# Summing pairs of weight products by an accumulating DMA ahead of TensorE's transposes

## Chip, cores and metric

One of the eight cores of a Trainium2 chip runs the kernel. The metric is the device time of the whole kernel in microseconds (us); lower is better.

## What is computed

The reference is one layer of a small language model in float32 for 2 x 2048 tokens of width 512: a lookup in a table of 168 softmax rows, a Mamba block (in_proj, causal convolution of four taps, SiLU, x_proj, softplus step sizes, a state scan over time with 16 states for each of 1024 channels, gate, out_proj), and a feed-forward block whose weights are given by indices. The changed lines serve that last part:

```python
def _ghost_linear(x, idx, lut):
    w = lut[idx]
    return jnp.einsum('bsh,oh->bso', x, w)
gate = _ghost_linear(x, gate_idx, lut)
up = _ghost_linear(x, up_idx, lut)
h = jax.nn.silu(gate) * up
return _ghost_linear(h, down_idx, lut)
```

`lut` has 16 values and the three index matrices (1376 x 512 twice, 512 x 1376) hold numbers from 0 to 15.

## The kernel before, in words

Five engines run programs of their own and meet at semaphores. A first stage, about 450 us, does all that comes before the scan; a second stage, the rest, runs the scan over 16 time chunks with out_proj and the feed-forward block beside it. The change lies in the first stage.

**Convolution steps.** The 4096 tokens are 8 chunks of 512 (TA), the 1024 channels 8 tiles of 128 (ET): 64 steps (STEPS). In step s TensorE gathers the in_proj rows by a one-hot matmul (`gather`, L778, two steps ahead), ScalarE copies them and applies the first tap (`first_tap`, L954), VectorE adds the three other taps (L1246), ScalarE applies SiLU (L974), TensorE multiplies by x_proj (`x_proj`, L793). GpSimd moves three halo columns of each step for the next chunk (`move_halo`, L608; a copy, L614, or a memset, L612, where a sequence ends) as soon as the step's last tap is done. Once a chunk the step sizes follow: a row is spread over PSUM (L809), ScalarE does Abs and Relu for eight tiles (L1008, L1010), later Exp and Ln (`soft_part`, L1013), VectorE adds the two parts (`add_soft_part`, L1232, instruction on L1237) and SP stores them to DRAM (`store_dt`, L474). ScalarE writes the next chunk's Abs and Relu only when that store has landed (L1007).

**Weight products.** The looked-up weights are built in SBUF as 33 tiles of 128 x 512, transposed. The first tile is made ahead; the other 32 in 16 pairs (WP), 128 x 1024 each. For each of the 16 values v VectorE writes one product, the pair's indices compared with v and multiplied by lut[v] (L1229, an int32 source, f32 out), into one of three buffers (`prod`, RING = 3). TensorE adds it into PSUM by eight transposes with the identity (`weight_item`, L764, matmul on L773). After 16 products ScalarE copies the pair to `ffw` (L990). The 256 products are dealt out over the steps by hand: four a step from step 8 (LEAD) on. On VectorE one follows the first tap, one the second and two the third (`conv`, L1239); on TensorE the four lie between the gather of step p + 2 and the x_proj of step p - 2 (L818 to L840). 56 steps carry four products; the last 32 products, in eight rounds after step 63, have no convolution beside them, only the last two x_proj, the last spread row and the softplus of the last chunks.

**SP's queue.** SP issues nearly all DMAs in one written order (L525 to L558). After the loop it loads the last pair of indices, then, ahead of the second stage, a tile of dt and u (`load_tile(0)`), rows of B and C, tile 1, and behind them come the remaining stores: u of chunk 7, dt of chunk 6, B and C of chunk 7, and, once all products are made, C again, B, and dt of chunk 7.

**GpSimd's queue.** After 56 halo moves GpSimd goes on to the second stage: dt times u (L656) and the scan's input (L691).

**Memory.** The words 0 to 3071 of the working region are used by the table's preparation at the start and, in the second stage, by tile 0, its product and the first scan input; they are idle in between.

Of the kernel before, what the change touches and what calls it, by code (L numbers as in the profile page):

```python
# [23 lines left out]
ALU = mybir.AluOpType  # L24
# [3 lines left out]
P = 128  # L28
# [20 lines left out]
LEAD = 8  # L49
RING = 3  # L50
TB = 256
NB = TOK // TB
# [146 lines left out]

def items_by(s):  # L200

    return min(WP * LUTN, max(0, 4 * (s + 1 - LEAD)))


def items_of(s):

    return range(items_by(s - 1), items_by(s))


def lm_tower_kernel(nc, ids_a, ids_b, table, norm_w, in_wT, conv_w, conv_b, xp_wT, dt_w, dt_b, a_log,  # L210
# [7 lines left out]
    with ExitStack() as ctx:  # L218
# [74 lines left out]
        rt = Region()  # L293
        xnt = rt.cut([DK, P + 3 * V1])
        stt = rt.cut([2, 16])
        bn = rt.cut([2, 6])
# [95 lines left out]
        widx_loaded = [sem(f"weight_index_loaded{j}") for j in range(2)]  # L392
        prod_ready = sem("weight_product_ready")
        prod_used = sem("weight_product_used")
        ffw_ready = sem("weight_tile_copied")
# [54 lines left out]
        def _(sp):  # L450
            def load_pair(j):
                if j >= 2:
                    sp.wait_ge(prod_ready, LUTN * (j - 1))
                sp.dma_start(widx_sb[j % 2].rearrange("p (a c) -> p a c", a=2),
                             widx[2 * j + 1:2 * j + 3, :, :].rearrange("a p c -> p a c")
                             ).then_inc(widx_loaded[j % 2], 16)
# [68 lines left out]
            for r in range(STEPS):  # L525
# [12 lines left out]
                if i > 1 and e == 2:  # L538
                    store_dt(i - 2)
            load_pair(WP - 1)  # L540
            load_tile(0)
            sp.wait_ge(gathered, STEPS)
# [9 lines left out]
            store_bc(NA - 1)  # L552
            sp.wait_ge(prod_ready, LUTN * WP)
            load_c(0, 2)
# [30 lines left out]
        def _(pool):  # L585
# [29 lines left out]

            for s in range(STEPS):
                if s < STEPS - ET:
                    move_halo(s)
# [58 lines left out]
            def scan_input(c, q):  # L677
                (e, g), pr = quad(q), q // QP
                at = QUADS * c + q
                pair = PAIRS * c + pr  # L680
                if q < QP and q % 2 == 0:
                    pool.wait_ge(b_loaded[g], 16 * (c + 1))
                if q % QP == 0:
                    if carries(c):
                        carry(c, pr)
                    pool.wait_ge(dtu_ready, pair + 1)
                if at >= ND:
                    pool.wait_ge(scanned, at - ND + 1)
                elif at == 1:
                    pool.wait_ge(prod_used, LUTN * WP)  # L690
                ins = nc.gpsimd.tensor_tensor(  # L691
                    dbu[at % ND], dtu[pair % 2][:, e % 2, :].rearrange("p (a t) -> p a t", a=1).broadcast_to(
                        [P, QN, TB]), b_rep[g], ALU.mult)
                if not carries(c):
                    ins.then_inc(dbu_ready, 1)
                    return
                ins.then_inc(dbu_product, 1)
                pool.wait_ge(head_ready, PAIRS * carry_chunk(c) + pr + 1)
                pool.wait_ge(dbu_product, QUADS * carry_chunk(c) + q + 1)
                n = NS * e + QN * g  # L700
                first = dbu[at % ND][:, :, 0:1]
                nc.gpsimd.tensor_tensor(  # L702
                    first, first, state[:, n:n + QN].rearrange("p (n a) -> p n a", a=1), ALU.add
                    ).then_inc(dbu_ready, 1)
# [20 lines left out]
        def _(pe):  # L725
# [37 lines left out]

            def weight_item(g):  # L764
                j, v = divmod(g, LUTN)
                if v == 0:
                    if j < 2:
                        pe.wait_ge(z_ready, (3, 4)[j])
                    else:
                        pe.wait_ge(ffw_ready, j)  # L770
                pe.wait_ge(prod_ready, g + 1)
                for c in range(2 * DK):
                    mm = nc.tensor.matmul(p_w[j % 2][:, P * c:P * c + P], prod[g % RING][:, P * c:P * c + P], ident[:],  # L773
                                          is_transpose=True, start=(v == 0 and c % DK == 0),
                                          stop=(v == LUTN - 1), skip_group_check=True)
                mm.then_inc(prod_used, 1)

# [40 lines left out]
            for p in range(STEPS + LEAD):  # L818
                if p + 2 < STEPS:
                    gather(p + 2)  # L820
                if p == 0:
                    in_proj_z(0, 0)
                elif p == 1:
                    in_proj_z(1, 0)
                elif p == 2:
                    first_tile()
                elif p == 3:
                    in_proj_z(0, 1)
                elif p == 4:
                    in_proj_z(1, 1)  # L830
                if p < STEPS:
                    for g in items_of(p):
                        weight_item(g)
                if 0 <= p - 2 < STEPS:
                    x_proj(p - 2)
                if p >= ET + 2 and (p - 2) % ET == 0:
                    spread_dt_row((p - 2) // ET - 1)
                if p >= STEPS:
                    for g in items_of(p):
                        weight_item(g)  # L840

# [87 lines left out]
        def _(act):  # L929
# [56 lines left out]
            def copy_weight_pair(j):  # L986
                act.wait_ge(prod_used, LUTN * (j + 1))
                if j == 4:
# [162 lines left out]
        def _(dve):  # L1151
# [69 lines left out]

            def weight_item(g):
                j, v = divmod(g, LUTN)
                if g < RING:
                    dve.wait_ge(one_used, 1)
                else:
                    dve.wait_ge(prod_used, g - RING + 1)
                dve.wait_ge(widx_loaded[j % 2], 16 * (j // 2 + 1))
                nc.vector.tensor_scalar(prod[g % RING], widx_sb[j % 2], float(v), lut_sb[:, v:v + 1], ALU.is_equal,  # L1229
                                        ALU.mult).then_inc(prod_ready, 1)  # L1230

# [6 lines left out]

            def conv(s, items):  # L1239
                i, e = divmod(s, ET)  # L1240
                dve.wait_ge(acc_ready, s + 1)
                if s >= 2:
                    dve.wait_ge(u_ready, s - 1)
                for m in (2, 1, 0):
# [4 lines left out]
                    if m:  # L1249
                        ins.then_inc(tap, 1)  # L1250
                        for g in items[2 - m:3 - m]:
                            weight_item(g)
                        dve.wait_ge(tap, 2 * s + 3 - m)
                    else:
                        ins.then_inc(conv_done, 1)
                for g in items[2:]:
                    weight_item(g)

# [9 lines left out]
            for s in range(STEPS):  # L1268
                i, e = divmod(s, ET)
                conv(s, items_of(s))  # L1270
                if s == 0:
# [5 lines left out]
            for s in range(STEPS, STEPS + LEAD):  # L1277
                if s == STEPS + 1:
                    add_soft_part(NA - 2)
                for g in items_of(s):  # L1280
                    weight_item(g)
            add_soft_part(NA - 1)
# [33 lines left out]
            def times_c(at):  # L1316
# [6 lines left out]
                elif at == 2:  # L1323
                    dve.wait_ge(prod_used, LUTN * WP)
                dve.wait_ge(scanned, at + 1)
# [58 lines left out]
```

## Time and profile before

| | |
|---|---|
| median of 3 runs | 2429.32 us (2427.45 to 2429.45) |
| profiled execution, its own time | 2427.11 us |
| its span, first to last instruction | 2425.3 us |
| busy: PE / DVE / ACT / POOL | 2178.5 / 2210.1 / 1640.4 / 1780.6 us |
| products, L1229 | 256, 189.7 us |
| transposes of products, L773 | 2048, 242.8 us |
| mean granted TensorE clock | 0.943 of full |

PE is TensorE, PEld its weight loads, DVE VectorE, ACT ScalarE, POOL GpSimd, SP the engine that issues most DMAs; SPq is its queue. Times in the trace count from the start of the span. Matmuls of one engine overlap, so that a group's busy time is less than its count times a mean. A row of the chain of waits names what the end of the program hung on at that time, merged over neighbours.

### The profile page before, as it was taken

How to read it: one execution, taken by the hardware profiler on the slowest of the kernel's cores; microseconds unless marked ns; L12 is line 12 of the kernel's file. 1: busy time of each engine (PE TensorE's matmuls, PEld its weight loads, DVE VectorE, ACT ScalarE, POOL GpSimd, SP SyncE). 2: the span in 40 equal slices, each digit the busy share in tenths (PEclk: the TensorE clock that was granted, in tenths of full speed). 3: DMA queues.
4: the chain of work that ended last, by engine and by line, in shares of the span. 5: the costliest groups of instructions: out<-in, count | busy, mean ns of one | idle time of the engine just before them, and what ended most of it. 6: DMA issues, size and time to landing. Idle time of an engine off the chain costs nothing.

```text
span 2425.3 us, 33906 instructions
## 1 busy us (share of the span) xinstructions
PE 2178.5 (90%) x11323; PEld 1588.1 (65%) x11352; DVE 2210.1 (91%) x1783; ACT 1640.4 (68%) x4349; POOL 1780.6 (73%) x1631
## 2 busy tenths in 40 slices
PE   7999998657989898998989898989898989898999
PEld 3666666545757585757576767676666666676756
DVE  6888888999999999999999999999999999999940
ACT  3767875756767676767676767676767776776632
POOL 0111110568899999999999989899999999999932
PEclk9999999656999999999999999999999999999999
DMA  4333335213122222222121213131313131313000
GB/s 150 109 128 109 108 115 185 87 42 89 47 84 70 72 71 71 85 61 92 52 92 48 100 45 105 36 105 35 105 35 105 36 113 38 107 40 100 23 14 13
DMA packets 90452, 189.15 MB, mean 78 GB/s; under 512 B 12206, under 2 KB 45614, under 8 KB 90278
## 3 DMA queue, kind: packets, MB, share of 16 engines
q1 hardware_dynamic: 76454, 153.44, 19.2%
q0 software_dynamic: 9216, 25.17, 4.6%
q10 hardware_dynamic: 4608, 8.39, 0.9%
q8 instruction: 89, 1.46, 0.3%
q14 instruction: 85, 0.70, 0.1%
HBM read 143.47 MB, written 43.50 MB: 77 GB/s over the span
## 4 chain that ended last, share of the span: by engine, by line
DVE 48%; issue 19%; PE 16%; POOL 10%; ACT 4%; DMA 2%; DVEq 0%; POOLq 0%; SPq 0%; ACTq 0%
DVE psum L1313 38%; POOL work L691 7%; DVE work L1326 6%; PE psum L773 4%; PE psum L869 2%; PE psum L887 2%; PE psum L881 2%; DMA work<-token_r,work 1%; DVE work L1237 1%; PE psum L800 1%; PE psum L790 1%; ACT work L1018 1%; DVE work L1246 1%; PE psum L909 1%; POOL work L672 1%
## 5 line engine op out<-in xcount | busy, mean ns | idle before, releaser
L691 POOL TENSOR_TENSOR work<-work 128x1024 f32<-128x1024 f32 x512 | 1227.0, 2401 | 67.7 <-DVE psum L1313 35.5
L1313 DVE TENSOR_TENSOR_SCAN psum<-psum,work 128x1024 f32<-128x1024 f32 x512 | 1171.4, 2288 | 0.0
L1140 ACT ACTIVATE psum<-work,small 128x255 f32<-128x255 f32 x2048 | 845.8, 458 | 0.0
L909 PE MATMUL psum<-ident,work 128*128 128x128 f32 x4096 | 595.7, 293 | 200.1 <-DVE work L1326 200.0
L909 PEld LDWEIGHTS psum<-ident,work 128*128 128x128 f32 x4096 | 498.1, 150 | 385.2 <-DVE work L1326 231.7
L1326 DVE TENSOR_TENSOR work<-psum,work 128x1024 f32<-128x1024 f32 x512 | 625.4, 1221 | 43.5 <-DVE psum L1313 1.9
L881 PE MATMUL psum<-work,ffw 128*128 128x256 f32 x2816 | 650.1, 379 | 0.8 <-ACT work L1085 0.8
L881 PEld LDWEIGHTS psum<-work,ffw 128*128 128x128 f32 x2816 | 516.2, 190 | 67.2 <-issue 6.7
L1056 ACT ACTIVATE small<-psum 128x4 f32<-128x4 f32 x448 | 77.2, 172 | 444.4 <-DVE work L1326 443.4
L887 PE MATMUL psum<-ffw,work 128*128 128x512 f32 x704 | 323.4, 593 | 0.0
L773 PE MATMUL psum<-ident,work 128*128 128x128 f32 x2048 | 242.8, 278 | 22.8 <-DVE work L1229 22.8
L773 PEld LDWEIGHTS psum<-ident,work 128*128 128x128 f32 x2048 | 233.1, 144 | 41.8 <-DVE work L1229 30.4
L869 PE MATMUL psum<-outw,work 128*128 128x512 f32 x512 | 249.7, 624 | 0.0
L614 POOL COPY work<-work 128x3 f32<-128x3 f32 x48 | 45.4, 950 | 246.7 <-DVE work L1246 246.7
L1229 DVE TENSOR_SCALAR work<-work 128x1024 f32<-128x1024 int32 x256 | 189.7, 748 | 40.1 <-PE psum L773 37.3
L887 PEld LDWEIGHTS psum<-ffw,work 128*128 128x128 f32 x704 | 124.9, 190 | 113.9 <-issue 113.8
L672 POOL TENSOR_TENSOR work<-work 128x256 f32<-128x256 f32 x176 | 128.1, 728 | 69.8 <-ACT work L1094 68.3
L1246 DVE SCALAR_TENSOR_TENSOR work<-work 128x512 f32<-128x512 f32 x192 | 143.1, 746 | 22.3 <-ACT work L974 21.7
L869 PEld LDWEIGHTS psum<-outw,work 128*128 128x128 f32 x512 | 97.7, 206 | 87.9 <-issue 87.9
L1135 ACT ACTIVATE psum<-small 128x4 f32<-128x4 f32 x512 | 89.3, 174 | 83.2 <-DVE work L1326 62.8
L675 POOL TENSOR_TENSOR work<-work 128x256 f32<-128x256 f32 x176 | 127.9, 727 | 13.8
L702 POOL TENSOR_TENSOR work<-work,small 128x4 f32<-128x4 f32 x448 | 89.7, 200 | 65.1 <-POOL work L691 1.3
(108 smaller groups left out, 1594.0 us busy)
## 6 DMA issues: line engine op xcount, KB each, us to landing
work<-bc SPq DMA_DIRECT2D x128, 512.0 KB, 4.2
work<-chan SPq DMA_DIRECT2D x64, 512.0 KB, 3.5
chan<-work SPq DMA_DIRECT2D x32, 512.0 KB, 4.4
chan<-work SPq DMA_DIRECT2D x16, 1024.0 KB, 7.2
work<-widx SPq DMA_DIRECT2D x16, 512.0 KB, 3.6
out<-work ACTq DMA_DIRECT2D x32, 256.0 KB, 2.0
ffw<-in_wT SPq DMA_DIRECT2D x2, 2048.0 KB, 10.6
work<-ids_a SPq DMA_DIRECT2D x8, 256.0 KB, 3.5
```

Of the source, the lines that this page charges most:

```text
L672: nc.gpsimd.tensor_tensor(g[:, 0, :], g[:, 0, :], g[:, 1, :], ALU.mult).then_inc(gate_x_up, 1)
L691: ins = nc.gpsimd.tensor_tensor(dbu[at % ND], dtu[pair % 2][:, e % 2, :].rearrange("p (a t) -> p a t", a=1).broadcast_to([P, QN, TB]), b_r ...
L773: mm = nc.tensor.matmul(p_w[j % 2][:, P * c:P * c + P], prod[g % RING][:, P * c:P * c + P], ident[:], is_transpose=True, start=(v == 0 and ...
L869: mm = nc.tensor.matmul(bank, yg[:, e, tt], outw[:, e, :], start=(e == 0), stop=(e == ET - 1))
L881: mm = nc.tensor.matmul(bank[:, TB * m:TB * m + TB], ffw[:, OT * m + n, P * d:P * d + P], xn2t[:, d, :], start=(d == 0), stop=(d == DK - 1))
L887: mm = nc.tensor.matmul(bank, mid[:, o, P * n:P * n + P], ffw[:, 2 * OT + o, :], start=(o == 0), stop=(o == OT - 1))
L909: mm = nc.tensor.matmul(p_yt[:, e % 2, b2, :], hc[at % NG][:, i, P * b2:P * b2 + P], ident[:], is_transpose=True, start=(q % QP == 0 and i ...
L1140: nc.scalar.activation(hq[at % 2][:, i, 1:TB], tiles[pair % 2][:, e % 2, 0, 1:TB], ACT.Exp, scale=a_neg[:, n:n + 1]).then_inc(da_ready, 1)
L1229: nc.vector.tensor_scalar(prod[g % RING], widx_sb[j % 2], float(v), lut_sb[:, v:v + 1], ALU.is_equal, ALU.mult).then_inc(prod_ready, 1)
L1246: ins = nc.vector.scalar_tensor_tensor(out=(pre[s % 2] if m == 0 else src), in0=xin[:, e, m:m + TA], scalar=cw[:, e, m:m + 1], in1=src, op ...
L1313: nc.vector.tensor_tensor_scan(h, h, dbu[at % ND].rearrange("p i t -> p (i t)"), 0.0, ALU.mult, ALU.add).then_inc(scanned, 1)
L1326: nc.vector.tensor_tensor(hc[at % NG], hq[at % 2], c_rep[g], ALU.mult).then_inc(hc_ready, 1)
```

## The change

Rounds are counted from 0 to 63, four products each, four rounds to a pair of tiles. In rounds 0 and 2 of each pair but the last (30 rounds in all) the first two products go to new buffers in the idle words: the first to `sum_a` (two buffers in turn), the second to `sum_b` (one). GpSimd waits for both and issues a DMA that adds `sum_b` into `sum_a`, 128 x 1024 f32. TensorE takes `sum_a` at the start of the following round with eight transposes, ahead of that round's four products. The other products go through the ring of three as before. SP waits for the last sum's use ahead of `load_tile(0)`, whose place `sum_a` shares. GpSimd's DMA of round s - 8 stands in its queue ahead of the halo move of step s; its loop has eight turns more. VectorE writes 256 products as before; TensorE transposes 196 products and 30 sums.

```diff
@@ -48,6 +48,8 @@
 WP = (WTILES - 1) // 2
 LEAD = 8
 RING = 3
+ROUNDS = 4 * WP
+SUM_IN = (0, 2)
...
-def items_by(s):
-
-    return min(WP * LUTN, max(0, 4 * (s + 1 - LEAD)))
-
-
-def items_of(s):
-
-    return range(items_by(s - 1), items_by(s))
+def is_sum(r):
+
+    return r % 4 in SUM_IN and r < ROUNDS - 4
+
+
+SUM_ROUNDS = [r for r in range(ROUNDS) if is_sum(r)]
+SINGLES = [(r, 4 * (r % 4) + m) for r in range(ROUNDS) for m in range(2 if is_sum(r) else 0, 4)]
+SUMS = len(SUM_ROUNDS)
+
+
+def singles(r):
+
+    return [g for g, (at, v) in enumerate(SINGLES) if at == r]
+
+
+def sums_by(r):
+
+    return sum(1 for at in SUM_ROUNDS if at < r)
+
+
+def singles_by(r):
+
+    return sum(1 for at, v in SINGLES if at < r)
 
...
+        sum_a = [Region(2 * DM * i).cut([2 * DM]) for i in range(2)]
+        sum_b = Region(4 * DM).cut([2 * DM])
...
+        part_ready = sem("summed_product_parts_ready")
+        summed = sem("product_parts_summed")
+        sum_used = sem("summed_product_used")
...
-                    sp.wait_ge(prod_ready, LUTN * (j - 1))
+                    sp.wait_ge(prod_ready, singles_by(4 * (j - 1)))
+                    sp.wait_ge(part_ready, 2 * sums_by(4 * (j - 1)))
...
@@ -538,6 +561,7 @@
                 if i > 1 and e == 2:
                     store_dt(i - 2)
             load_pair(WP - 1)
+            sp.wait_ge(sum_used, SUMS)
             load_tile(0)
             sp.wait_ge(gathered, STEPS)
             load_b(0, 0)
@@ -550,7 +574,7 @@
             store_u(NA - 1, 1)
             store_dt(NA - 2)
             store_bc(NA - 1)
-            sp.wait_ge(prod_ready, LUTN * WP)
+            sp.wait_ge(prod_ready, len(SINGLES))
...
-            for s in range(STEPS):
+            def sum_parts(r):
+                k = sums_by(r)
+                pool.wait_ge(part_ready, 2 * k + 2)
+                nc.gpsimd.dma_start(sum_a[k % 2], sum_b, accum_op=ALU.add).then_inc(summed, 16)
+
+            for s in range(STEPS + LEAD):
+                if s >= LEAD and is_sum(s - LEAD):
+                    sum_parts(s - LEAD)
                 if s < STEPS - ET:
                     move_halo(s)
...
-            def weight_item(g):
-                j, v = divmod(g, LUTN)
-                if v == 0:
-                    if j < 2:
-                        pe.wait_ge(z_ready, (3, 4)[j])
-                    else:
-                        pe.wait_ge(ffw_ready, j)
-                pe.wait_ge(prod_ready, g + 1)
+            def turn_product(j, product, first, last):
                 for c in range(2 * DK):
-                    mm = nc.tensor.matmul(p_w[j % 2][:, P * c:P * c + P], prod[g % RING][:, P * c:P * c + P], ident[:],
-                                          is_transpose=True, start=(v == 0 and c % DK == 0),
-                                          stop=(v == LUTN - 1), skip_group_check=True)
-                mm.then_inc(prod_used, 1)
+                    mm = nc.tensor.matmul(p_w[j % 2][:, P * c:P * c + P], product[:, P * c:P * c + P], ident[:],
+                                          is_transpose=True, start=(first and c % DK == 0), stop=last,
+                                          skip_group_check=True)
+                return mm
+
+            def weight_round(r):
+                if r > 0 and is_sum(r - 1):
+                    k = sums_by(r - 1)
+                    pe.wait_ge(summed, 16 * (k + 1))
+                    turn_product((r - 1) // 4, sum_a[k % 2], False, r % 4 == 0).then_inc(sum_used, 1)
+                if r == ROUNDS:
+                    return
+                for g in singles(r):
+                    j = r // 4
+                    first = g == singles_by(4 * j)
+                    last = g + 1 == singles_by(4 * j + 4) and not is_sum(r)
+                    if first:
+                        if j < 2:
+                            pe.wait_ge(z_ready, (3, 4)[j])
+                        else:
+                            pe.wait_ge(ffw_ready, j)
+                    pe.wait_ge(prod_ready, g + 1)
+                    turn_product(j, prod[g % RING], first, last).then_inc(prod_used, 1)
...
-                if p < STEPS:
-                    for g in items_of(p):
-                        weight_item(g)
+                if LEAD <= p < STEPS:
+                    weight_round(p - LEAD)
...
                 if p >= STEPS:
-                    for g in items_of(p):
-                        weight_item(g)
+                    weight_round(p - LEAD)
...
             def copy_weight_pair(j):
-                act.wait_ge(prod_used, LUTN * (j + 1))
+                if j < WP - 1 and SUMS > 0:
+                    act.wait_ge(sum_used, sums_by(4 * j + 4))
+                act.wait_ge(prod_used, singles_by(4 * j + 4))
...
-            def weight_item(g):
-                j, v = divmod(g, LUTN)
+            def product(j, v, out):
+                return nc.vector.tensor_scalar(out, widx_sb[j % 2], float(v), lut_sb[:, v:v + 1], ALU.is_equal, ALU.mult)
+
+            def weight_product(r, n):
+                j, v = r // 4, 4 * (r % 4) + n
+                if v == 0:
+                    dve.wait_ge(widx_loaded[j % 2], 16 * (j // 2 + 1))
+                if is_sum(r) and n < 2:
+                    k = sums_by(r)
+                    if k == 0 and n == 0:
+                        dve.wait_ge(z_banked, 4)
+                        dve.wait_ge(one_used, 1)
+                    if n == 0:
+                        if k >= 2:
+                            dve.wait_ge(sum_used, k - 1)
+                    elif k > 0:
+                        dve.wait_ge(summed, 16 * k)
+                    product(j, v, sum_b if n else sum_a[k % 2]).then_inc(part_ready, 1)
+                    return
+                g = SINGLES.index((r, v))
                 if g < RING:
                     dve.wait_ge(one_used, 1)
                 else:
                     dve.wait_ge(prod_used, g - RING + 1)
-                dve.wait_ge(widx_loaded[j % 2], 16 * (j // 2 + 1))
-                nc.vector.tensor_scalar(prod[g % RING], widx_sb[j % 2], float(v), lut_sb[:, v:v + 1], ALU.is_equal,
-                                        ALU.mult).then_inc(prod_ready, 1)
+                product(j, v, prod[g % RING]).then_inc(prod_ready, 1)
...
                     if m:
                         ins.then_inc(tap, 1)
-                        for g in items[2 - m:3 - m]:
-                            weight_item(g)
+                        if r >= 0:
+                            weight_product(r, 2 - m)
                         dve.wait_ge(tap, 2 * s + 3 - m)
                     else:
                         ins.then_inc(conv_done, 1)
-                for g in items[2:]:
-                    weight_item(g)
+                if r >= 0:
+                    for n in (2, 3):
+                        weight_product(r, n)
...
-                for g in items_of(s):
-                    weight_item(g)
+                for n in range(4):
+                    weight_product(s - LEAD, n)
```

## Rows read from the trace of the kernel before

**Rows 1.** The page, part 1: busy time, share of the span, instructions.
```profile
PE 2178.5 (90%) x11323; PEld 1588.1 (65%) x11352; DVE 2210.1 (91%) x1783; ACT 1640.4 (68%) x4349; POOL 1780.6 (73%) x1631
```
**Rows 2.** Windows, one chunk of eight steps: length, busy, clock, DMA.
```profile
178.79:226.92 48.13, 44.64 (x303) 32.26 (x307) 42.86 (x61) 37.06 (x49) 5.82 (x9) 1.00 0.36 117
```
**Rows 3.** Line 1229, VectorE's products: what they waited for, us and times.
```profile
  PE psum L773: 37.3, 40
```
**Rows 4.** The chain of waits in the first stage: start, us, what.
```profile
74.64 3.50 PE psum L773 x32
80.09 3.50 PE psum L773 x32
...
178.79 1.97 PE psum L773 x16
...
226.92 1.97 PE psum L773 x16
...
294.39 0.98 PE psum L800 x2
295.37 0.98 PE psum L790 x4
...
298.19 1.28 ACT L1014
```
**Rows 5.** The order of time on VectorE: start, us, line.
```profile
266.52 4.49 DVE L1237 TENSOR_TENSOR work<-work 128x2048 f32<-128x2048 f32 x2
...
274.24 1.41 DVE L1229 TENSOR_SCALAR work<-work 128x1024 f32<-128x1024 int32 x2
...
287.04 0.88 DVE L1219 TENSOR_SCALAR work<-work 128x512 bf16<-128x512 int32 x2
```
**Rows 6.** GpSimd's indirect DMAs, plain and accumulating; packets around one accumulate, 580 to 590.
```profile
L639 POOL DMA_INDIRECT work<-token_z,work x32: 937/960/1244, 449.3 to 2217.1; - x32
...
DMA to landing us min/median/max: 4.2/5.0/8.6
...
L647 POOL DMA_INDIRECT work<-token_r,work x32: 1551/1608/1639, 580.6 to 2345.3; - x32
...
DMA to landing us min/median/max: 4.8/4.9/5.1
...
q0 software_dynamic: 144, 0.26, 18.4%
```
**Rows 7.** The order of time on GpSimd, three halo moves.
```profile
178.12 1.31 POOL L612 MEMSET work<- 128x3 f32 x1 [8.40 <-DVE work L1246]
...
285.05 0.65 POOL L614 COPY work<-work 128x3 f32<-128x3 f32 x1 [5.26 <-DVE work L1246]
...
322.51 5.29 POOL L614 COPY work<-work 128x3 f32<-128x3 f32 x1 [8.39 <-DVE work L1246]
```
**Rows 8.** End of the stage: order of time, chain, and DMA from 401 to 423.
```profile
400.49 0.47 SPq L485 DMA_DIRECT2D work<-chan  x1
...
404.99 1.64 POOL L656 TENSOR_TENSOR work<-work 128x512 f32<-128x512 f32 x1 [53.62 <-DMA work<-chan]
405.40 7.71 DVE L1237 TENSOR_TENSOR work<-work 128x2048 f32<-128x2048 f32 x2
...
413.55 9.40 DMA chan<-work
...
423.04 0.78 ACT work L1008
...
GB/s 63 227 395 432 447 387 447 372 283 223 201 186 335 417 425 410 432 402 432 417 417 382 380 385 380 387 384 387 385 387 385 397 361 372 393 372 309 73 26 13
DMA packets 4498, 7.43 MB, mean 338 GB/s; under 512 B 208, under 2 KB 3344, under 8 KB 4496
```
**Rows 9.** A window with its clock, and the chain in it.
```profile
322.00:326.00 4.00, 4.00 (x23) 4.00 (x23) 4.00 (x7) 0.63 (x1) 3.49 (x1) 0.57 1.04 346
...
321.84 4.51 PE psum L773 x24
```

More of the change, by code:

```diff
@@ L689, in scan_input @@
                 elif at == 1:
-                    pool.wait_ge(prod_used, LUTN * WP)
+                    pool.wait_ge(prod_used, len(SINGLES))
                 ins = nc.gpsimd.tensor_tensor(
@@ L1237, in add_soft_part, with conv @@
                     nc.vector.tensor_tensor(d4, d4, soft[:, 4 * h:4 * h + 4, :], ALU.add).then_inc(dt_ready, 1)
-            def conv(s, items):
+            def conv(s):
                 i, e = divmod(s, ET)
+                r = s - LEAD
                 dve.wait_ge(acc_ready, s + 1)
@@ L1269, in _ @@
                 i, e = divmod(s, ET)
-                conv(s, items_of(s))
+                conv(s)
                 if s == 0:
@@ L1323, in times_c @@
                 elif at == 2:
-                    dve.wait_ge(prod_used, LUTN * WP)
+                    dve.wait_ge(prod_used, len(SINGLES))
                 dve.wait_ge(scanned, at + 1)
```

## The prediction

> **What bounds it now.** I read the page's shares first: VectorE and TensorE both near 90% of the span, so a mean settles nothing [rows 1]. The changed lines run only in the first 442 us, so I took the windows of that stretch: TensorE is busy 44.6 of 48.1 us, VectorE 42.9, at full clock; TensorE is ahead by little [rows 2]. The waits then say who ends last: VectorE's products wait 37.3 us in all for TensorE's transposes, 40 times [rows 3]. So TensorE leads there, not everywhere. The chain of waits shows in which order: the same piece returns at 178.79 and 226.92, so a chunk of eight steps takes 48.1 us. In its first half rounds of 32 transposes follow each other every 5.45 us: 3.50 for the transposes (0.875 a product), 0.98 for x_proj and 0.98 for the gather. The first chunk with products has that pace throughout (80.09 less 74.64), 43.6 us for eight steps. In the rest of a chunk ScalarE's softplus and then VectorE stand on the chain [rows 4].
>
> VectorE's own pace: two products in a row take 1.41 us, one 0.748, so successive instructions start 0.665 us apart, so seven of a step (three taps, four products) need 4.65 us; a chunk adds 4.4 us for the softplus sum after an odd step and 0.8 for the one-hots [rows 5]. Eight steps make 42.4, close to the 42.9 above.
>
> **What it removes.** 30 rounds lose one product of eight transposes: 30 x 0.875 = 26.2 us of TensorE, 28 rounds of it (24.5 us) while convolution steps still run. VectorE loses nothing: it writes all 256 products still. At best a pair of steps goes to TensorE's 7 x 0.875 + 4 x 0.98 = 10.05 us from 10.9.
>
> **What it adds: a latency inside a ring of three.** Call L the time from the end of a sum round's second part to the landing of its DMA. TensorE asks for that sum at the start of the next round, in order, ahead of four single products. Behind its wait stand those singles, x_proj and the next gather. VectorE goes on through one tap, two products of the round, then tap, product, tap, product, tap, product; its fourth single of the odd round needs the buffer that TensorE frees at L + 0.875 (sum) + 0.875 (first single) + 0.2 (two hand-overs) = L + 1.95. It is ready to write after nine intervals, 9 x 0.665 = 6.0 us. So from L = 4.05 VectorE stops. After that product it needs four more intervals and an end to the next second part, 5 instructions or 3.4 us. The period of two steps is then L + 5.35; once a chunk the softplus sum lies behind that product and adds 4.4. A chunk is 4L + 25.8. Break-even against 48.1 is L = 5.6.
>
> **L, from the nearest rows.** No row accumulates from SBUF. POOL's instruction for an accumulating gather of 256 KB takes 1.61 us and it lands 4.9 us after its start, thus 3.3 after its end; a plain gather of 512 KB takes 0.96 and lands after 5.0 (4.2 to 8.6). The accumulate's 144 packets keep 16 queues busy for 18.4% of 10 us, 1.84 us for 256 KB; a sum has 512 KB, so 1.8 more [rows 6]. I take 0.15 (wake) + 1.6 + 5.1 = 6.85 and add for POOL's port. The same rows of POOL show that port: a 3-element copy beside products and taps without a gap takes 5.29 us where it takes 0.65 otherwise, but a memset in the same place of a chunk, which only writes, takes 1.31, two products long [rows 7]. Writing descriptors is nearest to the memset, so I add one product, 0.65: L = 7.5. Low end 0.15 + 0.96 + 4.0 = 5.1 (like a plain gather, nothing for the port); high end 0.15 + 1.6 + 2.2 (every product in the way) + 5.1 = 9.05. POOL's queue costs nothing more: the halo copy ahead of the DMA was issued before VectorE's stop and passes in it. sum_b comes free at L and is wanted at L + 4.6, sum_a later still.
>
> The Trainium skill (SBUF — State Buffer, "SBUF: two separate sides") says that descriptors of a DMA issued from GpSimd can't be written while VectorE runs an instruction in a 2-port mode. The memset's row agrees as far as it goes; taken to the end, the rule makes the rival "shut out" below. The skill's fit (DMA: Bandwidth & Descriptors, "Anatomy of one DMA") is 2.0 us plus bytes over 436 GB/s, for 512 KB an estimate of 3.2 us; the traced gathers disagree with 5.0, and by 3.2 the ring would hardly stop.
>
> **Main stretch.** Six later chunks: 4 x 7.5 + 25.8 = 55.8 against 48.1, +7.7 each, 46. The first: 4 x 12.85 = 51.4 against 43.6, +7.8. Together +54 us. ScalarE's softplus, on the chain now [rows 4], falls beside the wait for the sum and costs nothing.
>
> **The end of the stretch: a wait in SP's queue.** The changed SP waits for all 30 sums ahead of load_tile(0). Queued behind it: five loads of B and C, tile 1, two stores of u, and the two stores of dt of chunk 6. Now these loads go from 400.5 on and the dt stores at 413.5, as soon as VectorE has added (405.40 plus 7.71); they land at 422.95, and at 423.04 ScalarE begins Abs and Relu of the last chunk, which leads over softplus to 448. That DMA is on the chain [rows 8]. After the change sum 30 needs, after the softplus sum: products of round 57 (its fourth held for TensorE's sum and first single), two parts, L, one sum. VectorE's addition ends 3.3 us earlier, about 409.8, since POOL's first multiplications (L656 and what follows it), beside which it takes 7.7 us instead of 4.4, move behind the DMAs. Then 3 x 0.7, 1.9 for the held product, 2 x 0.7, 7.5 and 1.1 give 424. The nine issues take 4.4 us, but data decide: 7.4 MB that now flow from 401 to 423 at 338 GB/s, wait included, run at the some 380 GB/s of the full slices, 19.5 us, and 1 for landing: 444.5. Against 422.95 that is +21.5, all on the chain, 17 with L = 5.1. POOL, SP's later loads and the last transposes have room.
>
> **Sum.** 54 + 21.5 = +76 on the profiled execution's 2427.1 (span 2425.3); the shown median is 2.2 higher. I give 2503. With L = 5.1: 7 x (4 x 5.1 - 22.3) = -13 and +17, about 2431. With L = 9.05: +97 and +23, 2547.
>
> **Rivals.** (1) *Faster: the DMA is hidden.* If L is under 4.05, nothing stops, TensorE gives back up to 24.5 us, and SP's wait still costs 18 (21.5 less what L is shorter): -6.5, 2421. Decisive point: the total turns at L = 4.9. For: only 3.3 us lie behind POOL's instruction. Against: every landing of POOL's DMAs is 4.2 or more. (2) *Shut out.* As the copy, descriptor writing waits until VectorE stops: L = 6.0 + 0.1 + 1.6 + 5.1 = 12.8, chunks of 77, +202, and +27 at the end: 2656. For: 5.29 us of the copy; against: the memset. (3) *The clock.* TensorE idles some 2.8 us of each 12.85. After a chain of gaps in TensorE's work about 320 us the clock was 0.57 in one window, about 1.2 GHz instead of 2.4, and 24 transposes took 4.51 instead of 24 x 0.109 = 2.6 us [rows 9]. If that came in each pair, +1.9 x 28: 2556. Against: 16 transposes at 178.79 and at 226.92, in the same place of other chunks, took 1.97 at full speed [rows 4]. (4) *The landing is as quick as a plain gather's*, 5.1: 2431, within or just over no change. That the change does nothing can be excluded: DMA and transposes are in program order.
>
> **How the numbers follow.** Forecast 0.60; clock 0.12; shut out 0.12; quick landing 0.09; hidden 0.07. The range 2430 to 2560 holds the forecast with both bounds, the clock and the quick landing; left out are shut out and hidden, 0.19. A measurement tells 0.2%, 5 us, from no change. Faster 0.07, same 0.05 (half of the quick landing), slower 0.88.
>
> **What would show it.** In the windows: chunks of 51 to 62 us, TensorE under 85% busy, VectorE idle for TensorE once per two steps for some 3.5 us. In the waits: TensorE for a DMA of work on work, some 30 times. POOL's DMA rows: 1.6 to 3.8 us, landing 6 to 9. The chain: that DMA, then the dt stores, landing over 30 us behind the end of VectorE's addition for chunk 6. Wrong would be: chunks under 48, DMAs landing within 5, or the dt stores landing within 12 us.

## The result and the profile after

The changed kernel takes 2469.62 us (median of 4 runs, 2466.9 to 2471.68), the kernel before 2428.49 beside it: a ratio of 1.0169, 95% interval 1.0156 to 1.0182, 41 us slower. The profiled execution's span is 2465.1 us against 2425.3.

The page's first part and the window of one chunk in the same place as [rows 1, 2], columns as there:

```profile
PE 2166.7 (88%) x11083; PEld 1563.1 (63%) x11112; DVE 2207.0 (90%) x1783; ACT 1640.2 (67%) x4349; POOL 1795.0 (73%) x1661
...
190.82:241.92 51.10, 43.91 (x272) 29.81 (x275) 42.85 (x60) 36.95 (x49) 9.64 (x12) 0.93 0.56 151
```

TensorE has 240 transposes fewer and saves only 11.8 us of busy time, VectorE's work is the same. A chunk that took 48.1 us takes 51.1, with TensorE's clock at 0.93 where it was 1.00.

The new DMA, GpSimd's instruction and its landing, and what VectorE's products waited for, as [rows 6, 3]:

```profile
L643 POOL DMA_DIRECT2D work<-work x30: 1133/1162/1166, 70.1 to 438.8; - x30
...
DMA to landing us min/median/max: 4.8/5.2/9.0
...
  PE psum L797: 57.9, 28
```

The instruction takes 1.13 to 1.17 us in all 30 cases, and the sum has landed 5.2 us after its start in the median. VectorE waits longer in all for TensorE than before (57.9 us against 37.3), but fewer times.

The spreading of the step sizes' row stands once in each chunk in the same place, a good milestone. In the order of time on TensorE it is line 809 before and line 852 after (start, us); first, seventh and last:

```profile
84.49 1.12 PE L809 MATMUL psum<-work 33*128 33x512 f32 x2
...
376.12 1.12 PE L809 MATMUL psum<-work 33*128 33x512 f32 x2
419.31 1.12 PE L809 MATMUL psum<-work 33*128 33x512 f32 x2
```
```profile
87.15 1.12 PE L852 MATMUL psum<-work 33*128 33x512 f32 x2
...
398.46 1.12 PE L852 MATMUL psum<-work 33*128 33x512 f32 x2
438.93 1.12 PE L852 MATMUL psum<-work 33*128 33x512 f32 x2
```

At the seventh milestone the kernel is 22.3 us late: 2.7 at the first and 3.3 in each of six chunks. The second stage's first scan instruction starts at 448.25 before and at 489.71 after, so the end of the stage adds 19.1 more. 1.7 us come back later. The loss thus has two places of like size. The end, on the chain of waits:

```profile
438.79 4.84 DMA work<-work
...
443.68 1.11 PE psum L797 x8
444.80 0.34 SPq L508
...
449.87 3.93 SPq L500
453.84 12.74 DMA chan<-work
...
467.34 0.77 ACT work L1053
```

The last sum lands, TensorE turns it, SP's wait ends, SP issues `load_tile(0)` (line 508) and eight other DMAs, and only then the dt stores of chunk 6 (line 500), which land at 466.58. Before, they landed at 422.95 [rows 8]. VectorE had finished its addition for them long before (order of time on VectorE):

```profile
429.06 4.47 DVE L1296 TENSOR_TENSOR work<-work 128x2048 f32<-128x2048 f32 x2
```

It ends at 433.5. It takes 4.47 us instead of 7.71 [rows 8]; GpSimd's first multiplications, which ran beside it before, start at 449.1 now. In e8 below, where the wait in SP's queue is the only edit and they are late too, it takes 4.49.

Counted up to the start of this addition, the first loss is 23.7 us (405.40 before, 429.06 now), and from there to the landing of the dt stores it is 20.0 more.

### The profile page after: what moved, and what is told of

Same layout as the page of the kernel before. It is cut to its first block, busy times and chain, and to the rows that moved or that the text cites. A ratio compares the mean times of both kernels' runs of the same rounds, so it can differ in the third digit from the quotient of the medians.

```text
span 2465.1 us, 33244 instructions
## 1 busy us (share of the span) xinstructions
PE 2166.7 (88%) x11083; PEld 1563.1 (63%) x11112; DVE 2207.0 (90%) x1783; ACT 1640.2 (67%) x4349; POOL 1795.0 (73%) x1661
## 4 chain that ended last, share of the span: by engine, by line
DVE 48%; issue 18%; PE 13%; POOL 12%; DMA 5%; ACT 3%; DVEq 0%; SPq 0%; POOLq 0%; ACTq 0%
DVE psum L1374 36%; POOL work L722 8%; DVE work L1387 6%; DMA work<-work 3%; PE psum L797 3%; PE psum L910 2%; DVE work L1306 2%; PE psum L928 2%; DVE work L1266 2%; PE psum L922 2%; DVE work L1296 1%; DMA work<-token_r,work 1%; PE psum L950 1%; POOL work L703 1%; POOL work L706 1%
## 5 line engine op out<-in xcount | busy, mean ns | idle before, releaser
L950 PE MATMUL psum<-ident,work 128*128 128x128 f32 x4096 | 597.9, 294 | 215.5 <-DVE work L1387 215.2
L950 PEld LDWEIGHTS psum<-ident,work 128*128 128x128 f32 x4096 | 499.8, 151 | 401.0 <-DVE work L1387 231.8
L797 PE MATMUL psum<-ident,work 128*128 128x128 f32 x1808 | 221.6, 282 | 58.9 <-DVE work L1266 43.7
L797 PEld LDWEIGHTS psum<-ident,work 128*128 128x128 f32 x1808 | 206.5, 146 | 88.7 <-DVE work L1266 44.7
L1266 DVE TENSOR_SCALAR work<-work 128x1024 f32<-128x1024 int32 x256 | 191.4, 762 | 59.2 <-PE psum L797 57.9
L643 POOL DMA_DIRECT2D work<-work x30 | 34.8, 1162 | 212.8 <-DVE work L1266 212.8
```

Source lines behind the costliest of these rows:

```text
L797: mm = nc.tensor.matmul(p_w[j % 2][:, P * c:P * c + P], product[:, P * c:P * c + P], ident[:], is_transpose=True, start=(first and c % DK ...
L950: mm = nc.tensor.matmul(p_yt[:, e % 2, b2, :], hc[at % NG][:, i, P * b2:P * b2 + P], ident[:], is_transpose=True, start=(q % QP == 0 and i ...
L1266: return nc.vector.tensor_scalar(out, widx_sb[j % 2], float(v), lut_sb[:, v:v + 1], ALU.is_equal, ALU.mult)
```

## Experiments

Two numbers of each profile tell most: the mean chunk, (seventh milestone less first) / 6, and the end, from the seventh milestone to the first scan.

| kernel | median us | before beside it | chunk | end |
|---|---|---|---|---|
| before | 2428.49 | | 48.6 | 72.1 |
| the change | 2469.62 | 2428.49 | 51.9 | 91.3 |
| e1_sp_order | 2464.03 | 2428.31 | 52.2 | 84.1 |
| e2_sum_last | 2458.62 | 2428.31 | 51.2 | 87.3 |
| e3_both | 2444.15 | 2428.31 | 51.0 | 74.1 |
| e4_no_dma | 2456.31 | 2428.31 | 51.0 | 85.2 |
| e5_parts_last | 2439.81 | 2427.09 | 48.1 | 89.9 |
| e6_parts_last_28 | 2423.53 | 2427.09 | 48.4 | 72.8 |
| e7_defer | 2473.59 | 2427.09 | 53.1 | 88.1 |
| e8_sp_wait | 2444.48 | 2427.09 | 48.6 | 89.8 |
| e9_halo_act | 2419.61 | 2428.82 | 47.7 | 72.2 |
| e10_before_halo | 2428.44 | 2428.82 | 48.7 | 72.1 |
| e11_long_landing | 2638.41 | 2428.82 | 75.3 | 112.1 |

### e1_sp_order: SP's wait behind the stores

```diff
             load_pair(WP - 1)
-            sp.wait_ge(sum_used, SUMS)
-            load_tile(0)
...
             store_bc(NA - 1)
+            sp.wait_ge(sum_used, SUMS)
+            load_tile(0)
```

> SP waits for the last sum and loads tile 0 only behind its stores of u, dt and B/C; nothing else changes. Theory (two separate costs: the ring of three held by a landing, some 22 us, and SP's wait ahead of the dt stores, some 20 us): the dt stores land about 10 us behind VectorE's addition again, and the kernel takes 2446 to 2452 us. Rival (the end of the stage hangs on the sums or their products themselves, wherever SP waits): no change, 2466 to 2472.

2464.03 us, ratio 1.0147 (1.013 to 1.0164): some 5 us better, neither case. The dt stores do go earlier. But SP's loads and stores now run while the last sums are added, and the chain of waits shows those sums landing late:

```profile
430.26 11.94 DMA work<-work
...
448.34 8.16 DMA work<-work
```

TensorE takes a sum first in its round, so the spread row behind it comes at 449.6 instead of 438.9. The gain of one wait went into another. This run alone does not price SP's wait.

### e2_sum_last and e3_both: the sum taken behind the singles

```diff
             def weight_round(r):
-                if r > 0 and is_sum(r - 1):
-                    k = sums_by(r - 1)
-                    pe.wait_ge(summed, 16 * (k + 1))
-                    turn_product((r - 1) // 4, sum_a[k % 2], False, r % 4 == 0).then_inc(sum_used, 1)
                 for g in singles(r):
...
+                if r > 0 and is_sum(r - 1):
+                    take_sum(r)
```

> TensorE takes a sum behind the four singles of the next round instead of ahead of them; SP's order stays as changed. Theory (the cost of the main stretch is the landing inside the ring of three): VectorE's waits for TensorE shrink, chunks fall from 51.9 to 48 us or below, some 22 us go and up to 24 more from the transposes saved; SP's wait ends 3 us later: 2425 to 2450. Rival (the DMA costs in another way, by its bytes or by GpSimd's port, or the clock): chunks stay near 52, total 2465 to 2475.

2458.62 us, ratio 1.013 (1.0113 to 1.0148), chunk 51.2. It lies between the two cases; of the 3.3 us that a chunk had lost, only 0.7 came back. So the landing ahead of the singles is a small part of the main loss. Something new came into most of its chunks, though. GpSimd's order of time (start, us):

```profile
302.68 9.92 POOL L638 COPY work<-work 128x3 f32<-128x3 f32 x1 [4.14 <-DVE work L1307]
312.55 1.40 POOL L643 DMA_DIRECT2D work<-work  x1
```

The sum's DMA stands behind a halo copy that takes 9.92 us here; in the changed kernel the longest of these copies takes 1.23 us. Copy and landing both lie on the chain of waits. The chunk from 187.96 to 238.70 has neither on its chain and still takes 50.7 us, so they are not what keeps the chunks long.

e3_both has this edit and that of e1.

> Both edits. Theory: the savings of transposes show, chunks of 45 to 48 us, total 2402 to 2428 and with it faster than the kernel before where the chunk is under 48.1. Rival (VectorE has the lead as soon as TensorE gives way, so that the transposes saved are worth nothing): 2426 to 2432.

2444.15 us, ratio 1.0064 (1.0047 to 1.0081), above both cases. Its end is 74.1, near that of the kernel before: with the sum last in the round, e1's edit works. The chunk of 51.0 is what remains, and neither of my theories explained it. The long halo copies (up to 9.9 us) are in it as in e2.

### e4_no_dma: no landing at all

The kernel leaves out the sum's DMA, so its result lacks the second product of each pair.

```diff
-                    pe.wait_ge(summed, 16 * (k + 1))
+                    pe.wait_ge(part_ready, 2 * k + 2)
...
-                        dve.wait_ge(summed, 16 * k)
+                        dve.wait_ge(part_ready, 2 * k)
...
-                nc.gpsimd.dma_start(sum_a[k % 2], sum_b, accum_op=ALU.add).then_inc(summed, 16)
```

> The accumulating DMA is left out, with it the second product of each pair in the output; TensorE and VectorE wait for the parts alone, all other orders as changed. Theory: without the landing the main stretch is faster than in the kernel before, chunks 44 to 46 us, 15 to 25 us less in all; SP's wait still costs some 14 to 18: total 2418 to 2432. Rival (the order of products and waits costs by itself, or SP's wait does not matter without the DMA): over 2440, or under 2412.

2456.31 us, ratio 1.0117 (1.0101 to 1.0134), chunk 51.0. The rival held: the theory that the landing makes the main loss fell. All but 0.9 us of a chunk's loss is there without any transfer. The chain of waits of this kernel shows where the time goes, and one row of the kernel before stands below it:

```profile
182.39 3.67 PE psum L796 x16
186.07 1.47 PE psum L842 x2
187.54 1.05 PE psum L851 x2
188.59 0.97 PE psum L832 x4
189.56 1.76 PE psum L796 x16
...
195.41 0.68 DVE work L1265
...
196.22 1.94 PE psum L796 x16
...
208.27 1.28 ACT L1056
...
224.80 4.40 DVE work L1295 x2
...
233.24 3.68 PE psum L796 x16
```
```profile
201.94 1.28 ACT L1014
```

The piece from softplus (the table load at 208.27) to the turn after VectorE's addition (233.24) is 24.97 us. Before it was as long: its table load at 201.94, above, and the turn at 226.92 [rows 4]. The other piece, 182.39 to 208.27, is 25.9 us against 23.1. First, in it two engines wait for each other in turn. In a sum round the parts come first, so TensorE has nothing to turn until the third product; then it turns two, does x_proj and gather, turns the sum and one single; and for that one VectorE's fourth single of the odd round stands waiting (4.37 us, until 191.35). One circle is TensorE's 1.94 + 0.98 + 0.97 + 1.76 = 5.65 us and VectorE's 4.9 (191.32 to 196.22), 10.6 together, against 10.9 of the kernel before: the transposes saved, 0.875 us in two steps, buy 0.3. So the circle loses nothing against the kernel before; it keeps the gain away. Second, the first row: 16 transposes took 3.67 us where they took 1.97 [rows 4], and x_proj 1.47 instead of 0.98, 2.2 us a chunk. TensorE's granted clock was 0.50 from 182.4 to 186.0, the lower of its two levels (1.2 GHz), and 1.00 from 196.3 to 198.0. It had stood idle before, until VectorE, behind its long addition, came to the third product. TensorE's order of time at this place, in e4, the changed kernel, the kernel before and e5 below:

```profile
182.39 3.67 PE L796 MATMUL psum<-ident,work 128*128 128x128 f32 x16 [5.13 <-DVE work L1265]
```
```profile
186.03 3.67 PE L797 MATMUL psum<-ident,work 128*128 128x128 f32 x16 [5.18 <-DVE work L1266]
```
```profile
224.26 1.09 PE L773 MATMUL psum<-ident,work 128*128 128x128 f32 x8 [2.39 <-DVE work L1229]
```
```profile
222.16 1.09 PE L797 MATMUL psum<-ident,work 128*128 128x128 f32 x8 [1.60 <-DVE work L1267]
```

With both parts first there is nothing to turn until the third product, so the wait is 5.1 us instead of 2.4. The changed kernel has the same wait (4.7 to 5.2 us) in all six chunks and the slow turn behind it (3.3 to 3.7 us). So in e4 the order costs mostly by the clock: 2.2 of the 2.7 us by which this piece grew. No run holds the clock apart from the order. With the 0.3 us a circle gained, about 1 us of the difference is left that these two do not cover.

### e7_defer: the changed order without sums

TensorE turns both parts one after the other at the start of the next round; all 2048 transposes are done. GpSimd issues no DMA, and VectorE's second part waits until TensorE has turned the pair before it.

```diff
-                    pe.wait_ge(summed, 16 * (k + 1))
-                    turn_product((r - 1) // 4, sum_a[k % 2], False, r % 4 == 0).then_inc(sum_used, 1)
+                    pe.wait_ge(part_ready, 2 * k + 2)
+                    turn_product((r - 1) // 4, sum_a[k % 2], False, False)
+                    turn_product((r - 1) // 4, sum_b, False, False).then_inc(sum_used, 1)
...
-                        dve.wait_ge(summed, 16 * k)
+                        dve.wait_ge(sum_used, k)
```

> No DMA and no sum: TensorE turns both parts one after the other at the start of the next round, all 2048 transposes, the full result. It has the changed order alone. Theory (the order costs by itself): chunks of 51 to 54 us though no transfer is waited for, total 2450 to 2475. Rival (order is harmless, the transfer or its port is the cost): chunks of 48 to 49 us, total under 2445 with SP's wait in it.

2473.59 us, ratio 1.019 (1.0173 to 1.0207), chunk 53.1: as the theory said. The order alone, with no work removed and no transfer, costs more than the whole change (SP's wait at the end is in both). Its order loads the rounds unevenly as well: two products are turned in one, six in the next.

### e5_parts_last: the singles first

```diff
-SINGLES = [(r, 4 * (r % 4) + m) for r in range(ROUNDS) for m in range(2 if is_sum(r) else 0, 4)]
+SINGLES = [(r, 4 * (r % 4) + m) for r in range(ROUNDS) for m in range(0, 2 if is_sum(r) else 4)]
...
-                if is_sum(r) and n < 2:
+                if is_sum(r) and n >= 2:
```

with the sum taken last as in e2 (`take_sum` holds the three lines that stood at the head of the round).

> In a sum round VectorE now writes the two single products first and the two parts last; TensorE takes the sum behind the four singles of the next round; SP's order as changed. Theory (the main stretch lost because TensorE has nothing to turn in a sum round until VectorE's third product, seven instructions into the step, whatever the DMA does): the wait goes, chunks fall from 51.1 to 46 to 48 us, total 2425 to 2440, SP's wait still in it. Rival (the loss is the clock's, or VectorE's ring of three itself): chunks stay at 50 or more, total 2452 or more.

2439.81 us, ratio 1.0048 (1.0032 to 1.0065), chunk 48.1: against e2's 51.2 the order of two pairs of products is worth 3.1 us a chunk. TensorE's wait at the place shown under e4 is 1.6 us here, and the chunk's clock 0.97 (179.54 to 226.77) against 0.93 in the changed kernel. The wait at the end is still in it (89.9). The total lies just inside the theory's range, the chunk just above its 46 to 48.

### e8_sp_wait: SP's wait alone, in the kernel before

```diff
             load_pair(WP - 1)
+            sp.wait_ge(prod_used, 4 * 59 + 1)
             load_tile(0)
```

> The kernel before with one line: SP waits for TensorE's first product of round 59 ahead of load_tile(0). Theory (SP's wait costs about 20 us by itself): the dt stores land near 445 instead of 423 us and the kernel takes 2447 to 2453. Rival (the end has room elsewhere): under 2435.

2444.48 us, ratio 1.0076 (1.0059 to 1.0092): 17.4 us for one wait in a queue, a little under the range, and the mean chunk untouched (48.6). Its chain of waits has the dt stores, issued behind the loads:

```profile
429.87 12.63 DMA chan<-work
```

They land at 442.5 instead of 422.95, though VectorE's addition is done earlier here too, at 409.6.

### e6_parts_last_28: both causes out

As e5, and `is_sum` ends four rounds earlier (`r < ROUNDS - 8`), so that 28 sums are left.

> The same, and the two sum rounds behind the last convolution step are ordinary rounds, so 28 sums; the last one is used before the point at which SP loaded tile 0 in the kernel before. Theory (both costs gone): chunks of 46 to 48 us, the dt stores land 10 us behind VectorE's addition, total 2408 to 2428, at or under the kernel before. Rival (SP's wait was not what held the dt stores): 15 us or more above that, over 2435.

2423.53 us, ratio 0.9984 (0.9974 to 0.9993): just faster than the kernel before and within the theory's range, though the chunks of 46 to 48 did not come: the mean is 48.4. The end is 72.8, so SP's wait costs nothing once the last sum is early. The chunks are uneven, 47.1, 49.4, 47.2, 48.9, 48.3 and 49.6. GpSimd's order of time in the fifth shows why (start, us):

```profile
285.04 0.86 POOL L643 DMA_DIRECT2D work<-work  x1 [5.56 <-DVE work L1267]
285.64 13.31 POOL L638 COPY work<-work 128x3 f32<-128x3 f32 x2
298.90 1.15 POOL L643 DMA_DIRECT2D work<-work  x1
```

The halo copy of [rows 7] again: the two of the row take 13.3 us, the longest 13.2 for three elements a partition, until VectorE has a gap at 298.8, and the next sum's DMA stands behind it in GpSimd's queue.

### e9_halo_act and e10_before_halo: the halo moves on ScalarE

```diff
             def silu(s):
...
+                if s < STEPS - ET:
+                    ends = (i + 1) * TA % SEQ == 0
+                    nc.scalar.activation(xin[:, e, 0:HALO], xin[:, e, TA:TA + HALO], ACT.Copy,
+                                         scale=0.0 if ends else 1.0).then_inc(halo_ready, 1)
```

and GpSimd moves none; e9 is e6 with it, e10 the kernel before with it.

> The 28-sum kernel with parts last, and the halo moves on ScalarE behind each SiLU, so that GpSimd's queue holds nothing but the sums' DMAs in the convolution steps. Theory (a halo copy that is kept out of SBUF by a VectorE without a gap, 13.2 us long twice, held the DMA queued behind it and made three chunks of 48.9 to 49.6 us): all chunks at 46.5 to 47.5 us, total 2413 to 2421. Rival (these chunks are long by the clock, or ScalarE's 48 extra copies cost what the queue gives): 2422 to 2428.

> The kernel before with the halo moves on ScalarE alone. In it nothing waits behind GpSimd's copies in the stage (their longest is 5.3 us, eight steps ahead of need), so every theory expects no change or ScalarE's 0.2 us a step on its softplus part: 2426 to 2433. A gain of more than 4 us would say that e9 owes its time to the halo and not to the sums.

e9: 2419.61 us, ratio 0.9965 (0.9951 to 0.9978), the fastest of the study, 9 us under the kernel before. Five chunks are 46.0 to 47.7 us, one is still 49.4, not the 46.5 to 47.5 that the theory gave for all. In that one ScalarE waits 5.6 us for a dt store to land, against 3.7 in the chunk before it; that this makes the difference is not shown. e10: 2428.44, ratio 1.0001 (0.9992 to 1.001), no change. So the halo move is worth something only where a sum's DMA is queued behind it.

### e11_long_landing: the ring under a long L

```diff
+                nc.gpsimd.dma_start(aside, sum_b).then_inc(aside_stored, 16)
+                pool.wait_ge(aside_stored, 16 * (k + 1))
                 nc.gpsimd.dma_start(sum_a[k % 2], sum_b, accum_op=ALU.add).then_inc(summed, 16)
```

> The changed kernel with each sum held back by one more DMA: GpSimd first stores sum_b to DRAM and waits for it, so L is some 4.5 to 5.5 us longer (10 to 12). Theory (with a long landing the ring of three stops VectorE and the period of two steps is L + 5.35, a chunk 4L + 25.8): chunks of 66 to 74 us, total 2570 to 2620. Rival (the landing lies beside softplus and the order's own waits for most pairs also when it is long): chunks under 62, total under 2545.

2638.41 us, ratio 1.0865 (1.0845 to 1.0884), chunk 75.3, above both ranges. A stretch of its chain of waits, and the window of one chunk:

```profile
241.25 0.67 DVE work L1270
...
242.21 6.49 DMA aside<-work
...
248.99 4.52 DMA work<-work
...
253.56 3.69 PE psum L801 x16
...
257.94 0.75 DVE work L1310
```
```profile
248.59:324.06 75.47, 52.12 (x275) 37.35 (x274) 42.70 (x60) 37.47 (x49) 9.97 (x16) 0.82 0.44 130
```

Every pair of steps is now the circle of the prediction: second part, landing 11.6 us later, sum and first single, then VectorE. Four such landings in this stretch, from the end of the part, are 11.6, 11.5, 9.7 and 10.3, mean 10.8, and 4 x 10.8 + 25.8 = 69. Of the missing 6 to 7 us the clock is the nearest account: sum and first single take 3.4 to 3.7 us here instead of 1.75, four times a chunk, which makes 7.4, and the granted clock in these four turns was 0.50 to 0.54. The window's clock is 0.82.

## Why the prediction came out as it did

The measured 2469.6 us lie inside the range of 2430 to 2560 and the direction was right; the size was not: +41 where +76 was forecast, against the profiled executions +40.

**The end of the stage: right.** SP's wait ahead of `load_tile(0)` with the dt stores behind it was forecast at +21.5, VectorE's shorter addition included. From the addition's start to the landing of the dt stores 20.0 us were added, and e8 shows 17.4 for such a wait alone. The addition took 3.2 us less, as [rows 8] let expect. SP's wait ended 11.3 us behind it (14.2 forecast), and the stores landed 21.8 us later (20.5 forecast). The end's figure for the lower bound, 17, does not follow from the same sum: 21.5 less the 2.4 us by which L is shorter is 19, and "hidden", with a still shorter L, was given 18.

**L was mis-sized.** The forecast had 7.5: 0.15 of wake, 1.6 for GpSimd's instruction, 0.65 for the port, 5.1 of flight. Measured are 0.29, 1.16, nothing and 4.0, some 5.5 in the median; the taking over of the accumulating gather's 1.61 us and of its packets' time for the extra bytes [rows 6] was too dear. The lower bound of 5.1 was nearer. With L = 5.5 the formula 4L + 25.8 gives 47.8, no more than the 48.1 before: by it the main stretch would have lost nothing. That a loss was forecast there, and came, is luck as far as the formula goes.

**The formula left out two things, and that is the step that failed.** The sentence that ScalarE's softplus "falls beside the wait for the sum and costs nothing" holds for a long L only. With the real L the 25 us piece of a chunk stayed as it was. And the working looked at VectorE behind a late sum, not at TensorE in the sum round: with both parts first, it has nothing to turn for most of the step, and the ring of three holds nothing ahead. TensorE's wait of 5.2 us behind the addition was followed by a turn at half the clock (0.50 granted from 186.1 to 189.6). e4 and e7 show that this order costs, e5 that turning it round gives the loss back. Main stretch: +24 measured, +54 forecast; the two errors had opposite signs. The landing is not without a part: a chunk of the changed kernel is 0.9 us longer than one of e4, and its chain of waits has landings of 5.1 to 7.8 us in most chunks, though none in the one from 186 to 237, which takes 51.0 us all the same. For a long L the formula is borne out by e11, once the clock is counted.

**The signs.** The chunk of 51.1 us, the waits on the sum's DMA and the order of the chain at the end came as named. GpSimd's instruction (1.16 us where 1.6 to 3.8 were named), the landing (5.2 against 6 to 9), VectorE's wait (2.1 us in the mean of 28 against 3.5) and TensorE's busy share (86% of the chunk, against under 85%) did not.

**Rivals.** "Hidden" had named TensorE's 24.5 us as the prize; e4 shows that even a landing of zero would not have won it in this order. "Shut out" is excluded for the DMA: GpSimd's instruction took 1.13 to 1.17 us in all 30 cases. The copy's rows [rows 7] were no model for the DMA, but were one for a copy, and in e2, e5 and e6 such a copy held a DMA behind it. The Trainium skill (SBUF — State Buffer, "Who interferes with whom") states that a VectorE instruction with two SBUF inputs holds off GpSimd's reads and not its writes. This case's rows agree as far as they go: the memset of [rows 7] took 1.31 us and the sum's DMA instruction 1.13 to 1.17 in the changed kernel, the reading copy up to 13.2 in e6. But that copy was held over products with one input too, two in a row at times, of which the sentence does not speak. "The clock" came in part: not once a pair, but once a chunk, 2.2 us in e4, with a clock of 0.93 in the changed kernel's chunk. The rows held against it, 1.97 us for the turns at 178.79 and 226.92, belong to a piece of work that began behind a wait of 2.4 to 2.5 us; the change itself made this wait 5.2. Once a pair it came in e11.

## What to carry to other kernels

Work taken off an engine pays only if the engine it waits for hands over as early as before: write what the other engine can use at once first, and what has a transfer ahead of it last. A wait added to a DMA queue must be read with all that is queued behind it; here one line cost 17 us, because a store behind it gates another engine. Before a small GpSimd copy is put ahead of a DMA in one queue, look at how its time depends on VectorE's gaps.

## What was unexpected

An accumulating DMA of 512 KB within SBUF landed 4.8 us after its start at best and 5.2 in the median, about as soon as a plain gather of the same size (5.0), and after 8 to 12 us beside SP's loads (e1). A three-element GpSimd copy took 0.65 us in the median and 13.2 us where VectorE had no gap. TensorE's transposes at half clock followed a wait of 5.1 us behind VectorE's addition in each chunk of e4 (3.67 us for 16), waits of 3.8 to 4.3 us did the same in each chunk of e2, a wait of 2.4 us in the kernel before in some chunks only [rows 9].
